# First layer of a four-layer kernel: a loop over pairs of batches becomes one unrolled, software-pipelined program

### What does this kernel compute?

```python
def softmax_kernel(x, proj, is_query):           # proj: (32, 8)
    norm, ratio = x.shape[-1] ** (-0.25), proj.shape[0] ** (-0.5)
    xp = jnp.einsum('bhnd,md->bhnm', x * norm, proj)
    diag = jnp.sum(jnp.square(x), axis=-1, keepdims=True) * 0.5 * (norm * norm)
    stab = jnp.max(xp, axis=-1, keepdims=True) if is_query else jnp.max(xp, axis=(-1, -2), keepdims=True)
    return ratio * (jnp.exp(xp - diag - stab) + EPS_K)       # EPS_K = 1e-4

q, k, v = (split(video @ W.T + b) for W, b in ((Wq, bq), (Wk, bk), (Wv, bv)))
qp, kp = softmax_kernel(q, proj, True), softmax_kernel(k, proj, False)
k_sum = jnp.sum(kp, axis=2)
denom = jnp.einsum('bhnm,bhm->bhn', qp, k_sum)
ctx = jnp.einsum('bhnm,bhnd->bhmd', kp, v)
out = jnp.einsum('bhnm,bhmd->bhnd', qp, ctx) / denom[..., None]
x = layer_norm(video + merge(out) @ Wo.T + bo, g2, be2)
return layer_norm(x + jax.nn.relu(x @ W1.T + b1) @ W2.T + b2, g3, be3)
```

### Which lines change?

One straight-line program replaces the loop. It has rounds b = -2 to 10; in a round each engine works on up to six batches' parts: the middle (features and attention) of batch b, the front (transpose, projections, lengths) of b+1, the input norm of b+2, the output product and first norm of b-1, the feed-forward part of b-2, and the last two norms of b-3. The eight PSUM banks are no longer tied to lanes: four hold the keys' features of the batch in the middle until VectorE subtracts from them in place of a copy, and serve between as accumulators; two rings of two banks carry everything brief, one emptied by VectorE and one by ScalarE. The constant 1e-4 on the queries' features becomes the bias of the copy after their transpose; on the keys' features it becomes a product of `v` with a constant tile and a constant term in the mask of the context; the factor 32**-0.5 is left out, since it cancels in the ratio; the bias of `v` is applied to the context. ScalarE applies all norms (scale and bias), GpSimd their gains and shifts and the squares for the lengths. The diff, without the lines that it takes out:

```diff
...
-        banks = [[ctx.enter_context(nc.psum_tensor(f"pf_bank{L}{i}", [P, 512], F32)) for i in range(4)]
-                 for L in range(LANES)]
+        ring = lambda name, n, shape: [sb(f"{name}{k}", shape) for k in range(n)]
+        held = [ctx.enter_context(nc.psum_tensor(f"pf_held{k}", [P, 512], F32)) for k in range(T)]
+        RB = 2
+        brief = {who: [ctx.enter_context(nc.psum_tensor(f"pf_{who}{k}", [P, 512], F32)) for k in range(RB)] for who in ("dve", "act")}
...
+        mv, rstd, nb = ([sb(f"{n}{k}", [P, B, T] + d) for k in range(4)] for n, d in (("mv", [2]), ("rstd", []), ("nb", [])))
+        y, yT, yb = sb("y", [P, T, D]), sb("yT", [P, S]), ring("yb", 4, [P, T, D])
+        qT, kT = ring("qT", 2, [P, S]), ring("kT", 2, [P, S])
...
+        within = lambda b: 0 <= b < B
+        rounds = range(-2, B + 3)
+        both = lambda t: slice(2 * t, 2 * t + 2)
+        IN_ROUND = {"dve": [("wo", 1, 1), ("qx", 0, T)],
+                    "act": [("x1T", 2, 1), ("yT", -1, 1), ("q", -1, 1), ("k", -1, 1), ("v", -1, 1), ("dg", -1, 1), ("dgt", -1, 1),
+                            ("qpT", 0, T), ("cx", 0, 1)]}
+        uses, place = {"dve": [], "act": []}, {}
+        for b in rounds:
...
+        def bank(name, c, k=0):
+            who, n = place[name, c, k]
+            return brief[who][n % RB]
+        FOR_W2, FOR_CM, FOR_NUM, FOR_DEN = range(4)
...
+        @block.tensor
+        def _(pe):
+            def claim(name, c, k=0):
+                who, n = place[name, c, k]
+                if n >= RB:
+                    pe.wait_ge(*emptied(*uses[who][n - RB]))
+                return brief[who][n % RB]
...
+            def key_features(m, t):
+                if t == 0:
+                    pe.wait_ge(qk_ready, 2 * m + 2)
+                if m == 0 and t == 0:
+                    pe.wait_ge(feats_ready, 1)
+                if t == FOR_W2 and m >= 3:
+                    pe.wait_ge(r2_ready, m - 2)
+                if t == FOR_CM and m:
+                    pe.wait_ge(cm_ready, m)
+                if t == FOR_NUM and m:
+                    pe.wait_ge(oT_ready, m)
+                if t == FOR_DEN and m:
+                    pe.wait_ge(rd_ready, m)
+                nc.tensor.matmul(held[t][:], tile(kT[m % 2], t), feats[:], start=True, stop=True).then_inc(kx_ps, 1)
...
+            def project(f):
+                if f == 0:
+                    pe.wait_ge(first_loaded, 16 * len(first_loads))
+                pe.wait_ge(yT_ready, f + 1)
+                nc.tensor.matmul(claim("q", f)[:], wq[:], yT[:], start=True, stop=True).then_inc(qk_ps, 1)
+                nc.tensor.matmul(claim("k", f)[:], wk[:], yT[:], start=True, stop=True).then_inc(qk_ps, 1)
+                dst = claim("v", f)
+                for t in range(T):
+                    last = nc.tensor.matmul(tile(dst, t), tile(yT, t), wv[:], start=True, stop=True)
+                last.then_inc(v_ps, 1)
...
+            def lengths(f):
+                dst = claim("dg", f)
+                pe.wait_ge(sq_ready, 2 * f + 2)
+                nc.tensor.matmul(dst[0:32, :], hsel[:], sqq[:], start=True, stop=True)
+                nc.tensor.matmul(dst[32:64, :], hsel[:], sqk[:], start=True, stop=True).then_inc(dg_ps, 1)
+            def turn_lengths(f):
+                dst = claim("dgt", f)
+                pe.wait_ge(dgT_ready, f + 1)
+                for t in range(T):
+                    last = nc.tensor.transpose(dst[:, t * 64:(t + 1) * 64], tile(dgT, t), ident[0:64, 0:64])
+                last.then_inc(dgt_ps, 1)
...
+            def contexts(m):
+                dst = held[FOR_CM]
+                if m >= 2:
+                    pe.wait_ge(h_ready, (m - 2) * FC + FOR_CM + 1)
+                pe.wait_ge(ke_ready, 2 * m + 2)
+                pe.wait_ge(v_ready, m + 1)
+                if m == 0:
+                    pe.wait_ge(constants_ready, 1)
+                left = lambda t, g: v[m % 2][:, t, 32 * g:32 * g + 32]
+                for t in range(T):
+                    for g in range(4):
+                        nc.tensor.matmul(dst[32 * g:32 * g + 32, 0:P], left(t, g), kp[:, t, g * P:(g + 1) * P], start=t == 0, stop=False)
+                        nc.tensor.matmul(dst[32 * g:32 * g + 32, 0:P], left(t, g), floor[:], start=False, stop=t == T - 1)
+                for t in range(T):
+                    for g in range(4):
+                        last = nc.tensor.matmul(dst[32 * g:32 * g + 32, P:2 * P], ones[:], kp[:, t, g * P:(g + 1) * P], start=t == 0, stop=t == T - 1)
+                last.then_inc(cm_ps, 1)
...
+            def attend(m):
+                pe.wait_ge(cx_ready, m + 1)
+                pe.wait_ge(qpT_ready, m * T + T)
+                for k, dst in enumerate((held[FOR_NUM], held[FOR_DEN])):
+                    for g in range(4):
+                        last = nc.tensor.matmul(dst[32 * g:32 * g + 32, :], cx[:, k, 32 * g:32 * g + 32], qpT[:, g, :], start=True, stop=True)
+                    last.then_inc(nd_ps, 1)
...
+            def widen(e):
+                pe.wait_ge(x1T_ready, e + 1)
+                for c in range(FC):
+                    if e + 2 < B:
+                        pe.wait_ge(kx_used, (e + 2) * T + c + 1)
+                    elif c == FOR_W2:
+                        pe.wait_ge(r2_ready, e)
+                    elif c == FOR_CM:
+                        pe.wait_ge(cm_ready, B)
+                    elif c == FOR_NUM:
+                        pe.wait_ge(oT_ready, B)
+                    nc.tensor.matmul(held[c][:], tile(w1, c), x1T[:], start=True, stop=True).then_inc(h_ps, 1)
+            def narrow(e):
+                dst = held[FOR_W2]
+                pe.wait_ge(h_ready, e * FC + FC)
+                for t in range(T):
+                    for c in range(FC):
+                        last = nc.tensor.matmul(tile(dst, t), hT[:, c, t * P:(t + 1) * P], w2[:, c, :], start=c == 0, stop=c == FC - 1)
+                last.then_inc(w2_ps, 1)
...
+            for b in rounds:
+                m, f, a, e = b, b + 1, b - 1, b - 2
+                if within(m):
+                    key_features(m, 0)
+                    key_features(m, 1)
+                if within(e):
+                    turn_x1(e)
+                if within(f):
+                    turn_input(f)
+                if within(m):
+                    key_features(m, 2)
+                    key_features(m, 3)
+                if within(a):
+                    output(a)
+                if within(m):
+                    query_features(m, 0)
+                    query_features(m, 1)
+                if within(f):
+                    project(f)
+                if within(m):
+                    query_features(m, 2)
+                    query_features(m, 3)
+                if within(e):
+                    widen(e)
+                if within(f):
+                    lengths(f)
+                    turn_lengths(f)
+                if within(m):
+                    contexts(m)
+                    turn_queries(m)
+                    turn_contexts(m)
+                if within(e):
+                    narrow(e)
+                if within(m):
+                    attend(m)
...
         @block.gpsimd
...
+            def largest_key(m):
+                pool.wait_ge(km_ready, m + 1)
+                nc.gpsimd.partition_all_reduce(stab[:], km[:], P, RMAX).then_inc(stab_ready, 1)
+            def squares(f):
+                if f:
+                    pool.wait_ge(dg_ps, f)
+                for k, (dst, src) in enumerate(((sqq, qT), (sqk, kT))):
+                    pool.wait_ge(qk_ready, 2 * f + k + 1)
+                    nc.gpsimd.tensor_tensor(dst[:], src[f % 2][:], src[f % 2][:], ALU.mult).then_inc(sq_ready, 1)
...
+            def affine1(a):
+                pool.wait_ge(n1_ready, a + 1)
+                ch.do(nc.gpsimd.tensor_tensor(x1[:], x1[:], bc(g2[:], T), ALU.mult))
+                ch.sync()
+                nc.gpsimd.tensor_tensor(x1[:], x1[:], bc(be2[:], T), ALU.add).then_inc(x1_ready, 1)
+                pool.wait_ge(x1_ready, a + 1)
+                if a >= 2:
+                    pool.wait_ge(r2_ready, a - 1)
+                nc.gpsimd.tensor_tensor(x1b[a % 2][:], x1[:], bc(b2[:], T), ALU.add).then_inc(x1b_ready, 1)
...
+            for b in rounds:
+                m, f, f2, a, g = b, b + 1, b + 2, b - 1, b - 3
+                if within(m):
+                    largest_key(m)
+                if within(g):
+                    inverse_root(2, g)
+                if within(f):
+                    squares(f)
+                if within(g):
+                    affine2(g)
+                if within(a):
+                    inverse_root(1, a)
+                if within(f2):
+                    inverse_root(0, f2)
+                if within(g):
+                    inverse_root(3, g)
+                if within(a):
+                    affine1(a)
+                if within(f2):
...
         @block.vector
...
+            def moments(k, c):
```

(229 more changed lines are left out.)

460 lines of the change are left out of this document (116 added, 344 removed).

### What does the profiler show before the change?

The page is one execution under the profiler, slowest core; times in us unless marked ns, Lnnn a source line. Parts: engine busy times, 40 slices in busy tenths (PEclk is TensorE's granted clock), DMA queues, the critical chain, the costliest instruction groups (busy, mean ns, idle before and its releaser), DMA issues. The chain is left out here.

```text
span 1967.4 us, 26210 instructions
## 1 busy us (share of the span) xinstructions
PE 1537.9 (78%) x8477; PEld 972.8 (49%) x8477; DVE 1349.8 (69%) x3332; ACT 993.9 (51%) x1645; POOL 758.6 (39%) x871
## 2 busy tenths in 40 slices
PE   5475757537999999968737999999999478699990
PEld 2343434324666666633314555555554456577770
DVE  4557676746677777725867777887784465588874
ACT  3232323211565666532442667777776434477772
POOL 1121222214455555332555112212200357488875
PEclk9687878765899999978966999999999589799995
DMA  7500000013222222100006543444440011344424
GB/s 227 197 0 0 0 0 0 1 37 93 68 68 70 70 70 70 33 12 0 1 6 159 133 111 90 121 123 122 116 96 14 23 51 47 117 134 127 133 62 129
DMA packets 96189, 144.20 MB, mean 73 GB/s; under 512 B 31138, under 2 KB 59939, under 8 KB 91952
## 3 DMA queue, kind: packets, MB, share of 16 engines
q1 hardware_dynamic: 91072, 134.18, 24.3%
q0 software_dynamic: 4992, 8.48, 1.3%
HBM read 104.25 MB, written 57.48 MB: 82 GB/s over the span
## 5 line engine op out<-in xcount | busy, mean ns | idle before, releaser
L1010 DVE TENSOR_REDUCE ctx_nm<-ctx_s 128x1 f32<-128x512 f32 x512 | 329.5, 681 | 95.1 <-PE ctx_s L1286 94.4
L1122 ACT ACTIVATE ctx_probs<-ctx_st 128x1024 f32<-128x1024 f32 x256 | 254.2, 1022 | 113.6 <-PE ctx_st L1302 109.3
L1010 DVE TENSOR_REDUCE rope_nm<-rope_s 128x1 f32<-128x128 f32 (+3 forms) x512 | 230.4, 481 | 88.1 <-PE rope_s L1289 85.6
L1122 ACT ACTIVATE rope_probs<-rope_st 128x1024 f32<-128x1024 f32 (+1 forms) x256 | 172.3, 702 | 141.4 <-PE rope_st L1302 140.4
L1286 PE MATMUL ctx_s<-ctx_kst,ctx_qst 96*128 96x512 f32 x512 | 219.7, 467 | 17.2 <-DMA ctx_kst<-ctx_contexts 8.2
L1286 PE MATMUL rope_s<-rope_kst,rope_qst 96*128 96x128 f32 (+3 forms) x512 | 186.2, 396 | 4.4 <-DVE rope_nm L1010 3.6
L1302 PE MATMUL ctx_st<-ctx_qst,ctx_kst 98*128 98x512 f32 x512 | 164.7, 404 | 2.3 <-ACT ctx_probs L1122 2.3
L1286 PEld LDWEIGHTS ctx_s<-ctx_kst,ctx_qst 96*128 96x128 f32 x512 | 100.3, 196 | 131.0 <-DVE ctx_nm L1010 54.9
L875 POOL TENSOR_SCALAR_AFFINE_SELECT rope_probs<-rope_probs 128x256 f32<-128x256 f32 x256 | 98.3, 409 | 172.5 <-ACT rope_probs L1122 172.0
L1302 PE MATMUL rope_st<-rope_qst,rope_kst 98*128 98x512 f32 (+3 forms) x512 | 141.7, 360 | 3.9 <-ACT rope_probs L1122 3.9
L2476 DVE TENSOR_TENSOR sw_hf<-sw_silu,sw_u 128x512 f32<-128x512 f32 x124 | 84.6, 682 | 85.5 <-ACT sw_silu L2246 52.6
(11 more groups left out here) (380 smaller groups left out, 3346.8 us busy)
## 6 DMA issues: line engine op xcount, KB each, us to landing
sw_raw<-in_L_ffn_all SPq DMA_DIRECT2D x24, 768.0 KB
sw_xs<-in_pad SPq DMA_DIRECT2D x65, 260.0 KB, 9.4
rope_halves<-rope_qk SPq DMA_DIRECT2D x24, 512.0 KB
ctx_halves<-ctx_qk SPq DMA_DIRECT2D x24, 512.0 KB, 6.0
ctx_qst<-ctx_contexts SPq DMA_DIRECT2D x32, 384.0 KB
ctx_kst<-ctx_contexts SPq DMA_DIRECT2D x32, 384.0 KB
rope_qst<-rope_halves SPq DMA_DIRECT2D x32, 192.0 KB
rope_kst<-rope_halves SPq DMA_DIRECT2D x32, 192.0 KB
```

The lines of the kernel that those rows point to most:

```text
L1010: nc.vector.tensor_reduce(nm[:, g, j * T + t:j * T + t + 1], bank("s", b, n)[:, 0:keys], AXX, ALU.max, negate=True).then_inc(s_used, 1)
L1122: nc.scalar.activation(probs[n // GH % 2][:, n % GH, u * units[0]:u * units[0] + units[u]], st_bank[u][:, 0:units[u]], ACT.Exp, scale=SCAL ...
```

### How long did it take before?

| | |
|---|---|
| median of 3 runs | 1964.24 us (1961.62 to 1968.32) |
| the profiled execution's own time | 1969.18 us |
| its span in the profile | 1967.4 us |
| mean granted TensorE clock, as a share of full speed | 0.873 |
| TensorE matmul (PE) busy, whole kernel | 1537.9 us (78%) |
| VectorE (DVE) busy | 1349.8 us (69%) |
| ScalarE (ACT) busy | 993.9 us (51%) |
| GpSimd (POOL) busy | 758.6 us (39%) |

### Did it help?

New time over old: 0.9736, so faster.

The kernel after takes 1914.98 us (median of 4 runs, 1901.78 to 1921.3) against 1965.24 us for the kernel before in the same comparison: a ratio of 0.9736, 95% interval 0.968 to 0.9793. It is faster, by 50 us where 98 us were forecast, and lies above the stated range. The profiled run is the one of 1918.26 us.

What follows compares the result with a forecast made beforehand. The first layer was taken as bound by order of work, afterwards by a chain through held banks: start 26, rounds 270, drain 38 us, ending near 334, 96 us earlier. Predicted 1866 us, range 1820 to 1905.

Steps and rivals of the forecast that it cites:

- bound by the order of the work: First layer before the change: no engine is full, both lanes sit in the same phase, one engine waits for the other.
- Sizes per engine: Work per batch in the first layer after the change: DVE 25 us, PE 32, ACT about 19, POOL 15.
- The chain through the held banks: First layer's rounds: features through reciprocal to the next batch's features, with in-order work between, 35 us against PE's 32.
- 270 were predicted: First layer: eight middle rounds, the first two and last two a little shorter, make 270 us.
- the predicted 334: End of the first layer: near 334 us rather than 430, 96 us earlier, other layers unchanged.
- The clock: PE in the first layer: 32 us a batch at clock 0.80, somewhat less if denser work raises the clock.
- The start: First layer's beginning: 26 us up to the first features.
- The drain: First layer's end: three draining rounds of short serial pieces, 38 us.
- The rival: First layer: in-order waits nearly serialise each round, over 47 us, plus fill and drain; about 1985 us; chance of slower 0.03.

### Why was the prediction right in direction and wrong in size?

**The main cause of the measured gain: more batches overlap.** The layer was bound by the order of the work, as predicted: in the loop PE was busy 251 us of 425. The change left PE's work about as it was (257 us) and shortened the time around it to 380. With the same instructions run one batch after another the kernel took 2152 us (one run) against 1915: within the new program the overlap is worth 231 us of the layer, and without it the program is slower than the old loop with its two lanes (1965). The other candidate, the elementwise work left out, is small: the loop with only the constants folded gained 16 us in time and 12.6 us of the layer's 45, 12.0 of them in its first step, where a rescaling no longer stood behind a long standstill of GpSimd. How the other 32 us divide between the deeper overlap and the moves of work between engines was not measured: the moves were never tried inside the old loop.

**Sizes per engine: right.** Predicted were 25 us of VectorE, 32 of PE, 19 of ScalarE and 15 of GpSimd a batch. The profile after has 202, 257, 159 and 115 us for eight batches: 25.3, 32.1, 19.8 and 14.4.

**The chain through the held banks, at 35 us a round: the chain was right, its GpSimd link was not.** The step that failed is the 35 us a round, which came from the engines' busy times and the in-order work: it took GpSimd at its 15 us of work a batch and put its standstill behind each maximum at nothing. Around every maximum over partitions the configuration of GpSimd changes, and it stands still for some 7 us behind it (6.8 to 7.4; 12.5 in the first round, with 13.3 ahead of it). Eight rounds took 306 us where 270 were predicted. With the maximum replaced by a copy, which takes the changes away, they took 265, and the layer ended 42 us earlier, at 343. So the standstills are the main part of the missing 51 us in the layer. That this kernel took 1869 us, near the predicted 1866, is in part luck: its layer still ended 9 us behind the predicted 334, and the unchanged layers took 1524 us in its profile against 1537 in that of the kernel before.

In the loop the same copy left the time as it was (ratio 0.9995). There the standstill ended together with ScalarE's work on the queries in the third and fourth step; in the first it did not, and the 6.4 us won there were lost again in the next two steps: in the third, products of TensorE took 5.6 us more, at a granted clock of 0.78 against 0.81. The new order exposed the standstill in every round. From round 3 on, VectorE needs GpSimd's inverse root for the last norms before it may shift the keys; with that norm moved behind the shift, rounds 3 to 7 took 10.8 us less and the kernel 1898 us. And the squares for the next batch's lengths moved to GpSimd, behind the same standstill, and the contexts stand behind them in TensorE's order. With the contexts taken ahead of the lengths as well, the kernel still took 1899 us, since ScalarE's order kept the queries' copies behind the lengths. Of the 42 us, 17.5 lie in round 0, 3.6 in rounds 1 and 2 and 20.9 in rounds 3 to 7; how the 10 us of these last that the later norm does not explain divide between squares and clock was not isolated.

On this, the Trainium skill, "GPSIMD Engine Reference", section 2.1, says that the first call to a freshly loaded kernel pays about 6 us for loading code, with no instruction in the profile to show it, and that one should budget for it. The traces agree for the side ahead: in the kernel before, whose keys' maxima were ready by then, the last change of configuration stands at 345.4 us and the maximum at 350.82, 5.4 us later. They also show a standstill on the side behind, 6.8 to 7.4 us, put down to "issue". That code is loaded there too is an inference: no row shows the loading.

```profile
L251 POOLq MODIFY_POOL_CONFIG  x8: 11/11/11, 37.9 to 345.4; - x8
```

**The clock.** PE was expected to run "somewhat less" than 32 us if denser work raised the clock. The mean granted clock of the layer did rise, from 0.80 to 0.87, but PE's busy time did not fall, since it had the product with the constant tile to do as well. Where PE had stood still for 4.71 us, the feed-forward products behind it took 6.29 us at 0.58; without that wait they took 3.60, in round 2 and, with the norm moved behind the shift, in round 5 too, there at a granted clock of 1.00. That wait was thus paid one and a half times (4.71 and 2.69 us). Removing a wait did not always pay so: in the run with the later norm PE stood still 3.93 us ahead of the contexts instead and took those at 0.55.

**The start, at 26 us: 7 too short.** First features came at 33.05 us. GpSimd does the addition of the output bias before the squares, and this waited for a load until 26.37 us, though the queries had been kept since 19.04; PE waited 9.34 us for the squares:

```profile
26.37 1.26 POOL L434 TENSOR_TENSOR pf_yb<-pf_y,pf_bo 128x512 f32<-128x512 f32 x1 [17.85 <-DMA pf_be<-in_L_attn_be]
27.59 1.04 POOL L426 TENSOR_TENSOR pf_sqq<-pf_qT 128x512 f32<-128x512 f32 x1
...
29.77 1.03 PE L288 MATMUL pf_act<-pf_sqq,pf_hsel 128*32 128x512 f32 x1 [9.34 <-POOL pf_sqk L426]
```

**The drain, at 38 us: 8 too short.** It took 45.7 us in the kernel after, and the same with the norm moved, with the contexts moved too, and with the copy. The last two norms of a batch form a serial piece of about 13 us, and two of these stand back to back at the end (final additions at 357.67, 371.49 and 384.48 us).

**The sum.** 7 us at the start, 36 in the eight rounds and 8 in the drain are the 51 us between the predicted end of the layer, 334, and the measured 385. The standstill in the 36 could be seen in the old timeline, at 6.97 us behind the fourth step's maximum, where nothing waited for it, and at 11.23 us in the first step, where TensorE did. The forecast time lay another 2 us lower than its own 96 us for the layer would give (1964 less 96 is 1868).

**The rival.** The prediction's other side, rounds of over 47 us through waits of each engine for another, did not come about: only round 0 reached 46.

### What carries over to other kernels?

When work is rearranged so that an engine stands on the chain, price it by what passes between its instructions in the old trace, not by its busy time: an idle gap that hid under other work becomes a wait for whoever now needs that engine next. In this kernel the maximum over partitions kept GpSimd from its next instruction for some 7 us, so nothing urgent should be queued behind it, neither there nor, through another engine's order, elsewhere. In a pipeline of in-order engines, moving one step on one engine may only hand the wait to the next engine's order: here one exchange on two engines together took 10.8 us off the rounds, and a further one on TensorE alone nothing off the time. And before a gain is put down to an edit, look whether it lies in the rounds on which the edit acts: a third of what the later norm seemed to gain did not. In the same way a time that does not change can hide a gain in one step and losses in others.

### What did the runs show of the hardware?

- The standstill behind a maximum over partitions was 6.8 to 7.4 us in rounds 1 to 7 and 12.5 us in round 0, in which the DMA engines were 93% busy; ahead of it GpSimd needed 13.3 us in that round, and hardly more than it waited for its input anyway in the others (in round 5 the maximum started 7.6 us into the round, and the copy in its place 7.6 us too). A round 0 that no edit touched took 46.1 us in one profile and 42.2 in another, with the two standstills 2.0 and 0.9 us shorter.
- VectorE's small sum `pf_ck` took 0.22 us with GpSimd idle and 1.14 us when GpSimd squared a 128x512 tile at the same time; the offsets `pf_nb` took 0.16 and 1.01 us. The Trainium skill, "SBUF — State Buffer", section "Who interferes with whom", says that a VectorE instruction with two inputs in SBUF contends with a GpSimd instruction that reads SBUF. The trace agrees: both have two such inputs.
